# A graph network on one core: wider distance products, totals one turn earlier, and sixteen row gathers ahead of stage 0

### Which function is being tuned?

```python
# layer 0
x = h[src]; y = h[dst]; c = w_comp[etype]
msg = einsum('eb,ebo->eo', c, einsum('ei,bio->ebo', x, weight))
a = tanh(relu(sum((x @ A1_w.T + A1_b) * (y @ A2_w.T + A2_b + rel_emb[etype]), -1) / sqrt(32)))
nei = segment_sum(a[:, None] * msg, dst, N)
last_e = segment_max(arange(E), dst, N)
curr = h[src[last_e]] @ self_loop_weight
x1 = layernorm(h + relu(where(in_deg > 0, nei + curr, 0)))
# layer 1
out = layernorm(x1 + segment_sum(edge_weight[:, None] * (x1[dst] - x1[src]), src, N))
```

### Which lines change?

The row constants get a second plane with zeros outside their half, so that all three distance products of a counting step run over 60 partitions. `shares` is rewritten so that all 52 steps stand ahead of turn 8 instead of turn 9, and the totals, the products of x and the chunk search move one turn up with `PLACE`. A new semaphore `start_ready` releases the fill scatters as soon as the start places are written; the end places are waited for later, ahead of the gathers of the sums. 16 instead of 10 row gathers are issued ahead of the start rows, and 9 instead of 15 within stage 0.

```diff
@@ -185,7 +185,7 @@
         key_i = early([P, W], I32)
         sort_words = early_at[0]
         feat_m = early([UP + KP, HH, P], BF16)
-        row_c = early([UP + KP, GC, P], BF16)
+        row_c = early([UP + KP, 2, GC, P], BF16)
         slot_c = early([UP + KP, VARIANTS, 2 * SW], BF16)
         hots = [early([P, DW], BF16) for i in range(3)]
         sort_end = early_at[0]
@@ -348,6 +348,7 @@
         totals_ready = sem("totals_ready")
         base_ready = sem("base_ready")
         place_ready = sem("place_ready")
+        start_ready = sem("start_ready")
         filled = sem("filled")
         type_ready = sem("type_ready")
         type_stored = sem("type_stored")
@@ -462,8 +463,8 @@
             side = (side + CUT) % 2
         sides.append(side)
         TURNS = len(sides) - 1
-        PLACE = 9
-        EARLY_ROWS = 2 * SQ
+        PLACE = 8
+        EARLY_ROWS = 3 * SQ + 1
         KEEP_STEP = 8 * P
         KEEP_FIRST = 3
         WARM = 16
@@ -647,7 +648,7 @@
 
 
             po.wait_ge(fill_zeroed, 16 * 8)
-            po.wait_ge(place_ready, 1)
+            po.wait_ge(start_ready, 1)
             for s in range(SLOTS):
                 if s % 4 == 0:
                     po.wait_ge(products_copied, s // 4 + 1)
@@ -686,6 +687,7 @@
                     po.wait_ge(last_src_ready, s // SQ + 1)
                 g.indirect_dma_start(curr[:, s, :], None, self_tab,
                                      bass.IndirectOffsetOnAxis(last_src[:, s:s + 1], 0)).then_inc(curr_in[s // SQ], 16)
+            po.wait_ge(place_ready, 1)
             for b in range(2):
                 po.wait_ge(sums_stored[b], 16 * (GROUPS // 2))
             for q, ss in enumerate(PIECES):
@@ -741,8 +743,8 @@
                 pe.wait_ge(feat_loaded[0 if i < FIRST_FEATS else 1], 16 * 3)
                 need(pe, hot_ready, i - 1)
                 for h in range(2):
-                    te.matmul(dist[i % 2][:, h * W:(h + 1) * W], feat_m[h * UP:h * UP + KP, i, :],
-                              row_c[h * UP:h * UP + KP, :, :].rearrange("k m j -> k (m j)"), start=True, stop=True)
+                    te.matmul(dist[i % 2][:, h * W:(h + 1) * W], feat_m[:, i, :],
+                              row_c[:, h, :, :].rearrange("k m j -> k (m j)"), start=True, stop=True)
                 te.matmul(dist[i % 2][:, 2 * W:DW], feat_m[:, i, :], slot_c[:, i % VARIANTS, :], start=True, stop=True
                           ).then_inc(dist_ready, 1)
                 if i >= 2:
@@ -787,7 +789,7 @@
                     m = te.matmul(base_ps, tri[:, :], tot_p[:, a:a + 1], start=(a == 0), stop=(a == 1))
                 m.then_inc(base_ready, 1)
 
-            shares = [24, 1, 5, 1, 5, 2, 5, 3, 5]
+            shares = [25, 1, 5, 1, 6, 2, 5, 2]
             shares += [HH - sum(shares)]
             counted = 0
             for n in range(TURNS + 1):
@@ -1074,6 +1076,7 @@
             v.memset(sixteen[:, :], 16.0)
             v.memset(dst_n[96:P, :], PAD).then_inc(dst_padded, 1)
             v.memset(slot_c[:, :, :], 0.0)
+            v.memset(row_c[:, :, :, :], 0.0)
             ve.wait_ge(pool_const, 6)
             v.tensor_scalar(cq_i[:, 0:1], cq_i[:, 0:1], UP - 1, 2, ALU.bitwise_and, ALU.logical_shift_right)
             v.tensor_scalar(p_i[:, :], p_i[:, :], 1, None, ALU.bitwise_and)
@@ -1122,8 +1125,10 @@
             link(v.scalar_tensor_tensor(line_w[:, :], line_hi[:, :], coef[:, 3:4], line_w[:, :], ALU.mult, ALU.add))
             link(v.scalar_tensor_tensor(line_w[:, :], line_lo[:, :], coef[:, 4:5], line_w[:, :], ALU.mult, ALU.add))
             link(v.tensor_scalar(line_w[:, :], line_w[:, :], coef[:, 0:1], None, ALU.subtract))
-            v.tensor_tensor(row_c[:, :, :], line_w[:, :].unsqueeze(1).to_broadcast([UP + KP, GC, P]),
-                            m_mask[:, :].unsqueeze(2).to_broadcast([UP + KP, GC, P]), ALU.mult)
+            for h in range(2):
+                kp = slice(h * UP, h * UP + KP)
+                v.tensor_tensor(row_c[kp, h, :, :], line_w[kp, :].unsqueeze(1).to_broadcast([KP, GC, P]),
+                                m_mask[kp, :].unsqueeze(2).to_broadcast([KP, GC, P]), ALU.mult)
             v.memset(zeros[:, :], 0.0)
             link(v.memset(zrow[:, :], 0.0))
             v.memset(zero_col[:, :], 0.0).then_inc(count_const, 1)
@@ -1191,7 +1196,7 @@
                 link(v.tensor_tensor(gap[:, :], dump_id[:, :], first_f[:, :], ALU.subtract))
                 link(v.tensor_tensor(gap[:, :], gap[:, :], empty[:, :], ALU.mult))
                 link(v.tensor_tensor(first_f[:, :], first_f[:, :], gap[:, :], ALU.add))
-                v.tensor_copy(start_u[:, :], first_f[:, :])
+                v.tensor_copy(start_u[:, :], first_f[:, :]).then_inc(start_ready, 1)
                 link(v.tensor_scalar(upto[:, :], upto[:, :], -1.0, 0.0, ALU.add, ALU.max))
                 v.tensor_copy(end_u[:, :], upto[:, :]).then_inc(place_ready, 1)
 
@@ -1241,6 +1246,8 @@
                 link(v.tensor_tensor(key[1 - at].rearrange("p (m h) -> p m h", m=GC), sort_ps.rearrange("p (m h) -> p m h", m=GC),
                                      sign[:, k - CUT - 1, :].unsqueeze(1).to_broadcast([P, GC, P]), ALU.mult))
                 at = 1 - at
+                if n == PLACE:
+                    place_nodes()
                 for j in reversed(range(k - CUT)):
                     strided(key[at], key[1 - at], 1 << j, sort_ready if j == 0 else None)
                     at = 1 - at
@@ -1250,8 +1257,6 @@
                 link(v.tensor_copy(high_half, sort_ps[:, W // 2:W]))
                 exchange(sort_ps[:, 0:W // 2], high_half, key[1 - at][:, 0:W // 2], key[1 - at][:, W // 2:W])
                 at = 1 - at
-                if n + 1 == PLACE:
-                    place_nodes()
                 for j in reversed(range(CUT - 1)):
                     strided(key[at], key[1 - at], 1 << j, sort_ready if j == 0 else None)
                     at = 1 - at
```

### What does the profiler show before the change?

The page is one execution under the profiler, slowest core; times in us unless marked ns, Lnnn a source line. Parts: engine busy times, 40 slices in busy tenths (PEclk is TensorE's granted clock), DMA queues, the critical chain, the costliest instruction groups (busy, mean ns, idle before and its releaser), DMA issues.

```text
span 1343.0 us, 34529 instructions
## 1 busy us (share of the span) xinstructions
PE 1124.3 (84%) x11254; PEld 673.8 (50%) x11254; DVE 1069.9 (80%) x3037; ACT 849.1 (63%) x1446; POOL 911.3 (68%) x962
## 2 busy tenths in 40 slices
PE   4996179999999999999999039998999989998995
PEld 1443034455555555555544026666666666666664
DVE  8988735798888788878875558888888878888886
ACT  6863034465666566656652038887888878887884
POOL 3003776777777777777777767777777777777772
PEclk9998565799999999999985569999999999999998
DMA  6601365755666565556652111111111111111110
GB/s 204 149 0 30 69 117 123 156 110 109 111 110 111 110 111 110 111 107 112 110 106 45 22 18 14 14 14 13 14 14 14 13 13 14 14 14 13 14 14 17
DMA packets 215981, 86.83 MB, mean 65 GB/s; under 512 B 189532, under 2 KB 205031, under 8 KB 215876
## 3 DMA queue, kind: packets, MB, share of 16 engines
q0 software_dynamic: 36912, 45.90, 20.4%
q1 hardware_dynamic: 178626, 39.55, 14.4%
q10 hardware_dynamic: 398, 0.83, 0.2%
HBM read 67.07 MB, written 19.13 MB: 64 GB/s over the span
## 4 chain that ended last, share of the span: by engine, by line
POOL 36%; PE 23%; DVE 19%; issue 16%; DMA 3%; DVEq 1%; ACT 1%; SPq 1%; POOLq 0%; ACTq 0%
POOL gx L702 30%; DVE z L1291 5%; PE ps L835 4%; DVE arena L1213 3%; PE ps L821 3%; PE ps L827 3%; PE ps L843 3%; DVE arena L1214 3%; POOL gx L675 2%; PE ps L849 2%; DVE yT L1296 2%; POOL arena L693 2%; PE ps L859 2%; PE ps L854 2%; DVE valT L1312 1%
## 5 line engine op out<-in xcount | busy, mean ns | idle before, releaser
L915 PE MATMUL ps<-arena 128*128 128x272 bf16 (+2 forms) x3744 | 492.2, 285 | 99.7 <-ACT arena L1044 79.6
L702 POOL DMA_INDIRECT gx<-x_tab,idx_dst x416 | 404.0, 971 | 138.2 <-issue 131.9
L675 POOL DMA_INDIRECT gx<-src_tab,sidx x416 | 395.2, 950 | 133.6 <-issue 123.1
L915 PEld LDWEIGHTS ps<-arena 128*128 128x128 bf16 x3744 | 345.0, 98 | 247.4 <-DVE arena L1428 120.6
L1428 DVE TENSOR_TENSOR arena<-arena 128x1020 bf16<-128x1020 bf16 x416 | 284.5, 685 | 21.0 <-DVE arena L1468 20.7
L1291 DVE TENSOR_TENSOR z<-ps,xsT 128x512 f32<-128x512 f32 x416 | 273.6, 679 | 23.5 <-PE ps L821 12.9
L1038 ACT ACTIVATE arena<-iota_k,arena 128x384 bf16<-128x384 f32 x416 | 229.9, 600 | 0.5 <-PE ps L915 0.5
L1044 ACT ACTIVATE arena<-arena,ones 128x1536 bf16<-128x1536 bf16 x104 | 163.8, 1575 | 3.4
L821 PE MATMUL ps<-compT,rep 48*128 48x512 bf16 x416 | 136.8, 412 | 0.2 <-issue 0.2
L835 PE MATMUL ps<-z,base_w 128*32 128x128 f32 x3328 | 124.4, 295 | 0.5 <-ACT sum_rows L996 0.5
L981 ACT ACTIVATE compT<-ps 48x512 bf16<-48x512 f32 x104 | 61.5, 591 | 88.7 <-PE ps L866 88.7
(11 more groups left out here) (246 smaller groups left out, 1316.0 us busy)
## 6 DMA issues: line engine op xcount, KB each, us to landing
types_b<-type_tab SPq DMA_DIRECT2D x104, 86.0 KB
fill_tab<-arena SPq DMA_DIRECT2D x8, 832.0 KB, 8.6
gx<-src_tab,sidx POOLq DMA_INDIRECT x416
fill<-fill_tab SPq DMA_DIRECT2D x104, 64.0 KB
scan_tab<-sum_rows SPq DMA_DIRECT2D x104, 64.0 KB
gx<-x_tab,idx_dst POOLq DMA_INDIRECT x416
keep_all<-keep_tab SPq DMA_DIRECT2D x52, 64.0 KB, 6.7
src_tab<-x_sb SPq DMA_DIRECT2D x4, 400.0 KB
```

Of the source, the lines that this page charges most:

```text
L675: g.indirect_dma_start(gx[b][:, c % STREAMS, :], None, src_tab, bass.IndirectOffsetOnAxis(sidx[:, c:c + 1], 0)).then_inc(gathered[b], 16)
L702: g.indirect_dma_start(g1[b][:, c % GC, :], None, x1_tab, bass.IndirectOffsetOnAxis(idx_dst[:, c:c + 1], 0)).then_inc(gathered1[b], 16)
L915: m = te.matmul(sums[h], row_hot[b][:, j, h * P:(h + 1) * P], spread[b][:, j, a, 0:cols], start=False, stop=True, skip_group_check=True)
```

### How fast was the old version?

| what | value |
|---|---|
| median of three executions | 1354.63 us |
| the profiled execution's own time / its span | 1344.81 us / 1343.0 us |
| TensorE busy, share of the span | 1124.3 us, 84% |
| VectorE busy | 1069.9 us, 80% |
| ScalarE busy | 849.1 us, 63% |
| GpSimd busy (gaps of 0.30 us between issues not counted) | 911.3 us, 68% |
| chain that ended last, by engine | GpSimd 36%, TensorE 23%, VectorE 19%, issue 16% |
| sort, counting and setup | 0 to about 164 us |
| stage 0 | about 164 to 740 us |
| self term, sums, stage 1, output | about 740 to 1343 us |
| one counting step, start to start on TensorE | 1.44 us |
| one Relu of a counting step on ScalarE | 1.36 us, 52 times |
| an indirect gather, start to start on GpSimd | 1.25 us |
| TensorE busy from 30 to 50 us, granted clock | 20.0 of 20 us, 1.00 |
| granted clock 120 to 170 / 190 to 230 / 230 to 250 / 250 to 260 us | 0.53 / 0.50 / 0.93 / 0.50 |
| waits of stage 0's source gathers for TensorE's reads | 10.5 us in 12 waits |

### What happened to the run time?

Slower: a run takes 0.65% more time than it did.

| | before | after |
|---|---|---|
| median of six executions | 1354.05 us (1349.37 to 1356.44) | 1364.41 us (1355.48 to 1370.48) |
| ratio to before, 95% interval | | 1.0065 (1.0037 to 1.0092) |
| the profiled execution / its span | 1344.81 / 1343.0 us | 1355.48 / 1353.7 us |
| one counting step, start to start on TensorE | 1.44 us | 1.76 us |
| turn 8 begins | 105.91 us | 119.62 us |

The change made the kernel slower, by 0.65% in the ratio and by 10.4 us in the medians (their quotient, 1.0077, lies inside the interval); the two profiled executions differ by 10.7 us. The last two rows of the table and the start gather account for that: +15.4 us at the start gather, -2.4 up to stage 1, -2.2 from there to the end (the 416 gather issues of stage 1 were busy for 401.7 us after and 404.0 before, without a cause in the change).

The account below looks back on a forecast made before the run. It took GpSimd's program order, issuing nearly without a pause from the first fill scatter to the end, as the bound. Terms +1.4 + 0.5 - 2.5 = -0.6 us; it predicted 1353.5 us, range 1342 to 1362.

Parts of the forecast that it names:

- The fills' release: GpSimd's fill scatters, one turn up: first fill near 110.3 instead of 116.94 us, 6.6 us won, mostly spent on rows.
- half a microsecond of delay for the counting: Counting ahead of turn 8: longer first share delays turn 0, third shape saves hundredths per step; 0.5 us of delay taken.
- case for slower: Wider products save nothing, turns 0, 4 and 8 come 2.7 us late, half clock lasts two groups longer: 1362 us.
- The rows out of stage 0: Six row gathers leave stage 0: four become waiting for TensorE, the last two save 2 x 1.25 = 2.5 us.
- +1.4 us for the start gather: GpSimd ahead of stage 0: with sixteen rows instead of ten, start gather at 164.7 instead of 163.37 us, 1.4 us later.

### Why was the prediction wrong?

**The main cause.** In the kernel before, the two 512-column products of a counting step used 28 partitions each, 0 to 27 and 32 to 59, directly behind each other, and TensorE ran them at the same time: one lasted 602 ns and the pair 0.60 us. Over 60 partitions each they no longer did: the pair held TensorE for 0.83 us instead of 0.54, the third product for 0.47 instead of 0.44, and the step rose from 1.44 to 1.76 us, 52 times, 16.6 us in all. The sort's turn 8 came at 119.62 us with the wide products and at 106.77 with the narrow ones in the otherwise same kernel: 12.9 us of the 16.6 arrived there. (Turn 8 of the kernel before was at 105.91; the other 0.9 us came with the new schedule.) The kernel went from 1354.05 to 1364.41 us. With the narrow products put back and all the rest of the change kept, the step was 1.44 us and the time 0.9987 of before (0.9943 to 1.0031); with the wide products alone and nothing else of the change, the time was 1.0108 of before (1.0029 to 1.0188). That it is the overlap, and not the wider operand, showed when the third product was moved between the two narrow ones with no shape changed: each narrow product held TensorE for 0.54 us, as the pair had before, and the step went to 1.97 us. With only one of the two made wide, the wide and the narrow one held it for 0.54 us each (one execution of each of these two kernels).

The Trainium skill's page "TensorE: Matmul & The Clock Gate", section "Part 3: Packing small matmuls — row/col tiling", says that small products whose operands start at different multiples of 32 partitions run concurrently. The trace agrees: 0.60 us for a pair of 602 ns each.

**The fills' release: right in its distances, wrong in where they start.** The fill scatters were released at the start places, one turn earlier. The prediction put the first fill 4.4 us behind turn 8 and the start gather 58.8 us behind turn 8. They came 4.5 and 59.1 us behind it. But it held turn 8 at 105.9 us, so it had the first fill at 110.3 where it came at 124.12, and the start gather at 164.7 where it came at 178.73.

**The step that failed: half a microsecond of delay for the counting.** The prediction hoped that giving the distance products one shape would save some hundredths of a microsecond per step, and took 0.5 us of delay for the counting that must now end before turn 8. The sign was wrong: each step lost 0.32 us, and turn 8 came 13.7 us late. Its case for slower went no further than products that save nothing, 2.7 us of delay, and left out that they could become dearer. The evidence was in the trace of before: the pair is 0.60 us long and one product 602 ns. A pair as long as one of its members is an overlap, and the prediction put nothing in its sum for losing it. TensorE was also busy for the whole 20.0 us between 30 and 50 us, and ahead of turns 0 to 8 its timeline shows idle stretches of at most 1.2 us, 4.2 us in all, so the sort could take up little of 16.6 us.

With the narrow products kept in the new schedule, the term would have been nearly right: turn 8 came 0.9 us later than before. Counting also began earlier in that execution, at 18.56 instead of 19.91 us, so part of the delay may be hidden there.

**The rows out of stage 0: the number met, the mechanism not shown.** Six row gathers left stage 0. The prediction had 2.5 us saved: two of six issues of 1.25 us, the other four turning into waits for TensorE. From the start gather to the first gather of stage 1 the kernel took 620.1 us before and 617.7 after, 2.4 less, with the waits for TensorE up from 10.5 to 15.1 us. But the half clock fell differently in the two traces (granted clock from 220 to 240 us: 0.70 before, 0.50 after), and other pairs of traces give other numbers. The kernel with the wide products alone took 625.2 us and waited 15.2 us, as long as the changed kernel: against 617.7 that is the full 7.5 us of six issues. Of these, 4.8 us had been paid earlier, since its start gather went out at 173.96 instead of 178.73 us. The changed kernel with narrow products took 607.4 us and waited only 1.5 us, 12.7 us less than before. So the agreement at 2.4 us is luck as far as these traces go, and the pair with equal waits speaks for all six rows counting.

**The rest of the change.** The prediction's sum was +1.4 us for the start gather, +0.5 for the counting and -2.5 for the rows, -0.6 us; from 1354.6 that gives 1354.0 us, and not the 1353.5 that it forecast. As a sum for the schedule with an undisturbed counting step it lies within what the changed kernel with narrow products showed: 2.35 us under before in the medians, and an interval from 0.57% faster to 0.31% slower. Its start gather went out at 166.00 us, 2.6 us later than before, where the prediction's terms gave 1.9. Whether that schedule wins anything stays open.

### What carries over to other kernels?

Two small matmuls on separate groups of 32 partitions that follow each other directly can cost as much as one. Before operands are padded to a common height, or another product is put between them, compare the mean length of one with the length of the pair in the trace. Where an engine leaves a critical chain almost no gaps, price each of its steps by start-to-start time and multiply by the count: 0.3 us in 52 steps outweighed everything else that the change did. And an earlier release of a queue wins nothing when the event that it waits for comes later than assumed. Last, a term that agrees in one pair of traces is not yet right: set it against a second pair.

### What did the runs show of the hardware beyond that?

- A change of shape between neighbouring products cost TensorE time. Two products over 60 partitions in a row held it for 0.83 us, one over 60 and one over 28 for 1.07, two over 28 with the 400-column product over 60 between them for 0.54 each; the products compared have 512 columns, and the granted clock was 1.00. The Trainium skill's page "TensorEngine Tiling (Array Packing)", section "Key Properties", says that a change of the tiling mode drains the engine; the 0.24 us between like and unlike pairs agree in direction, though no run separated a drain from, say, a later weight load.
- The granted clock differs between executions of one kernel: over thirteen executions of the kernel before, its mean lay from 0.898 (in the slowest, 1360.90 us) to 0.925 (in one of 1342.93 us). In stage 0 the traces differ in how long the half clock lasts. In the profiled execution of the changed kernel with narrow products, its fastest of ten (1336.74 us), the clock was back by 190 us; before it stayed at half until 230 us. No run separated the schedule's part in that from the variation between executions. The columns are the window, its length, busy time (instructions) of TensorE, its weight loads, VectorE, ScalarE and GpSimd, the granted clock, the DMA share and GB/s; first the changed kernel with narrow products, then before:

```profile
190.00:200.00 10.00, 8.67 (x129) 4.72 (x129) 8.60 (x20) 5.20 (x11) 7.56 (x9) 1.00 0.63 143
200.00:210.00 10.00, 9.02 (x131) 4.94 (x130) 8.73 (x21) 5.91 (x12) 7.56 (x9) 1.00 0.73 162
```

```profile
190.00:200.00 10.00, 10.00 (x99) 5.14 (x98) 5.69 (x13) 4.72 (x8) 7.56 (x9) 0.50 0.63 139
200.00:210.00 10.00, 10.00 (x80) 5.26 (x79) 5.79 (x12) 3.73 (x8) 7.32 (x8) 0.50 0.64 129
```

  Its gathers waited 1.5 us for TensorE in stage 0 instead of 10.5. The ten executions of that kernel lay between 1336.74 and 1358.24 us, so a single one, or its trace, cannot tell differences under about 1% apart.
